# All seventeen down projections of a mixture-of-experts block in three rounded passes, with the hidden rows made in place in four accumulator banks

## What was changed

The down weights join the gate and up weights in `nets_high` and `nets_low` (GpSimd splits all three per net during attention, and the split of eight down weights at once, `split_downs`, goes). In the feed-forward part every down product is three passes. GpSimd now multiplies silu by the expert's weights into `scaled`; VectorE multiplies `scaled` by the up bank and writes the product back into that bank; ScalarE rounds it and VectorE takes the rest, both reading the bank. There are four up banks instead of three. The rounded and low parts of x1T have two buffers, so that those of the next batch are made at steps 14 and 15. The sigmoid is taken from tanh instead of exp and a reciprocal. The down product follows three steps behind, and the fixed steps of norm and router change. The loop body holds two batches.

```diff
-UP_RING = 3
+UP_BANKS = 4
+UP_BANK = [0, 1, 2, 3, 0, 1, 2, 3, 0, 1, 2, 0, 3, 1, 0, 2, 3]
...
-    LAG = 4
-    RING = 6
+    LAG = 3
...
-        ps_route = c.ps_sum
-        ps_out = c.ps_turned
+        ps_route = ps_out = c.ps_turned
...
-        LN_IN, TURN_X1, COPY_X1T, GATE, ROUTE, TURN_COMBINE, COPY_COMBINE = 1, 5, 5, 6, 7, 14, 14
-        COPY_Y, TURN_Y, SUM_Y, LN_OUT = 3, 5, 6, 13
+        IN_STATS, IN_MOMENTS, IN_SCALE, IN_NORM = 0, 1, 2, (4, 5)
+        TURN_X1, COPY_X1T, GATE, SELECT, TURN_COMBINE, COPY_COMBINE = 6, 6, 7, (8, 9, 11), 12, 12
+        SPLIT_X1T = 14
+        r.x1T_high.append(sb("x1T_high_odd", [P, SEQ], F32R))
+        r.x1T_low.append(sb("x1T_low_odd", [P, SEQ], F32R))
+        COPY_Y, TURN_Y, SUM_Y, Y_STATS, Y_MOMENTS, Y_NORM = 2, 3, 3, 6, 7, (12, 13)
...
-                        pool.wait_ge(gated_done, NETS * b + s + 1)
-                        db, n = before(s, RING)
+                        pool.wait_ge(silu_done, NETS * b + s + 1)
+                        db, n = bank_before(s)
...
-                        pool.tensor_tensor(hidden[:, s % RING, :], gated[:, s % UP_RING, :], r.weights[:, e, :],
-                                           ALU.mult).then_inc(hidden_done, 1)
+                        pool.tensor_tensor(scaled[:, UP_BANK[s], :], silu[:, UP_BANK[s], :], r.weights[:, e, :],
+                                           ALU.mult).then_inc(scaled_done, 1)
...
+                act.copy(hidden_high[:, n % SPLIT_RING, :], ps_up[UP_BANK[n]][:]).then_inc(hidden_highs, 1)
...
-                dve.tensor_tensor(hidden_low[:, j % SPLIT_RING, :], hidden[:, n % RING, :],
-                                  hidden_high[:, j % SPLIT_RING, :].bitcast(F32), ALU.subtract
+                dve.tensor_tensor(hidden_low[:, n % SPLIT_RING, :], ps_up[UP_BANK[n]][:],
+                                  hidden_high[:, n % SPLIT_RING, :].bitcast(F32), ALU.subtract
                                   ).then_inc(hidden_split, 1)
...
+            def weigh_up(b, n):
...
+                    dve.wait_ge(scaled_done, EXPERTS * b + n)
+                    src = scaled[:, UP_BANK[n], :]
+                dve.wait_ge(up_ready, NETS * b + n + 1)
+                dve.tensor_tensor(ps_up[UP_BANK[n]][:], src, ps_up[UP_BANK[n]][:], ALU.mult
+                                  ).then_inc(hidden_done, 1)
...
                 for s in range(STEPS):
+                    if s > 0:
+                        weigh_up(b, s - 1)
+                    if s > 1:
+                        split_hidden(b, s - 2)
...
-                    pe.wait_ge(gated_done, NETS * (b + db) + n + 1)
+                    pe.wait_ge(hidden_split, NETS * (b + db) + n + 1)
                 low_weights(1, ps_u)
...
-                elif n % 2 == 1:
...
-                pe.matmul(ps_y[:], nets_down[:, n, :], hidden[:, n % RING, :],
-                          start=n == 0, stop=n == LAST).then_inc(down_done, 1)
+                pe.wait_ge(hidden_highs, NETS * b + n + 1)
+                pe.matmul(ps_y[:], nets_low[:, n, 2, :], high, start=n == 0, stop=False)
+                pe.matmul(ps_y[:], nets_high[:, n, 2, :], high, start=False, stop=False)
+                pe.wait_ge(hidden_split, NETS * b + n + 1)
+                pe.matmul(ps_y[:], nets_high[:, n, 2, :], low, start=False, stop=n == LAST).then_inc(down_done, 1)
...
-        dve.wait_ge(r.decayed, b + 1)
-        dve.tensor_scalar(r.decay1[:], r.decay[:], 1.0, None, ALU.add)
-        dve.drain()
-        dve.reciprocal(r.score[:], r.decay1[:])
+        dve.wait_ge(r.tanh_ready, b + 1)
+        dve.tensor_scalar(r.score[:], r.tanh[:], 0.5, 0.5, ALU.mult, ALU.add)
```

More of the change, by code:

```diff
@@ L136 @@
 NETS = EXPERTS + 1
-SPLITS = EXPERTS // 2
-SPLIT_RING = 4
+NET = 3
+SPLIT_RING = 6
 ROUTE_SCALE = 2.826
@@ L187, in build @@
         f = FirstNet(nc, whole, c)
[L188 to L191, removed]
+        attend = attention(nc, whole, r, c, f, stream, nets_high, nets_low, ident,
+                           x_tiles, xT, w_qkv, w_unit, w_nets, gate_wT, expert_bias, q_rows, k_rows)
+        feed = feed_forward(nc, whole, r, c, f, stream, nets_high, nets_low, ident, out_tiles)
         block = whole.enter_context(nc.Block())
@@ L327, in net_products @@
 def net_products(pe, nets_high, nets_low, r, s, j, dst, with_low=True):
-    pe.matmul(dst[:], nets_low[:, s, j, :], r.x1T_high[:], start=True, stop=False)
-    last = pe.matmul(dst[:], nets_high[:, s, j, :], r.x1T_high[:], start=False, stop=False)
+    pe.matmul(dst[:], nets_low[:, s, j, :], r.x1T_high[0][:], start=True, stop=False)
+    last = pe.matmul(dst[:], nets_high[:, s, j, :], r.x1T_high[0][:], start=False, stop=False)
     if with_low:
-        last = pe.matmul(dst[:], nets_high[:, s, j, :], r.x1T_low[:], start=False, stop=True)
+        last = pe.matmul(dst[:], nets_high[:, s, j, :], r.x1T_low[0][:], start=False, stop=True)
     return last
@@ L376, in add_context, with take_stats, join_stats @@
                        ALU.add).then_inc(c.added, 1)
-def take_moments(dve, r, tile, i):
-    for t in range(TILES):
+def take_stats(dve, r, tile, i, tiles=range(TILES)):
+    for t in tiles:
         dve.bn_stats(r.stats[:, i, t, :], tile(t))
+def join_stats(dve, r, i):
     dve.drain()
@@ L386, in take_moments @@
     last.then_inc(r.moments_ready[i], 1)
+def take_moments(dve, r, tile, i):
+    take_stats(dve, r, tile, i)
+    join_stats(dve, r, i)
 def take_scale(pool, r, b, i):
@@ L396, in take_scale, with normalise, normalise_stream @@
                        ).then_inc(r.scale_ready[i], 1)
-def normalise(dve, r, dst, tile, b, i, done):
+def normalise(dve, r, dst, tile, b, i, done, tiles=range(TILES)):
     dve.wait_ge(r.scale_ready[i], b + 1)
-    for t in range(TILES):
+    for t in tiles:
         last = dve.tensor_scalar(dst[:, t, :], tile(t), r.moments[:, i, t, 0:1], r.scale[:, i, t:t + 1],
                                  ALU.subtract, ALU.mult)
-    last.then_inc(done, 1)
+    if TILES - 1 in tiles:
+        last.then_inc(done, 1)
 def stream_tile(stream, b):
     return lambda t: stream[:, bass.ds(b * TILES + t, 1), :].rearrange("p o d -> p (o d)")
-def normalise_stream(dve, r, stream, b, first):
-    if not first:
+def normalise_stream(dve, r, stream, b, first, tiles=range(TILES)):
+    if not first and 0 in tiles:
         dve.wait_ge(r.x1_turned, b)
         dve.wait_ge(r.x1_kept, b)
-    normalise(dve, r, r.x1, stream_tile(stream, b), b, 0, r.x1_ready)
+    normalise(dve, r, r.x1, stream_tile(stream, b), b, 0, r.x1_ready, tiles)
 def keep_x1(pool, r, stream, b):
@@ L896, in body @@
                                 act.wait_ge(r.x1T_ready, 1)
-                                round_x1T(act, r)
+                                round_x1T(act, r, 0)
                             if i == GATE_AFTER and last:
-                                decay_gates(act, r, small_bank(last, "gate", 0), 0)
+                                halve_tanh(act, r, small_bank(last, "gate", 0), 0)
                             if i == LAST_COMBINE_AFTER and last:
@@ L1185, in before, with bank_before @@
         return (0, n) if n >= 0 else (-1, n + STEPS)
-    def splits(s):
-        n = s - 2
-        return n > 0 and n % 2 == 1
+    def bank_before(s):
+        n = s - 1
+        while UP_BANK[n] != UP_BANK[s]:
+            n -= 1
+        return (0, n) if n >= 0 else (-1, n + NETS)
     with ExitStack() as ctx:
@@ L1257, in body @@
                             pool.wait_ge(r.weights_loaded[e // 4], DMA * (b + 1))
-                        pool.wait_ge(gated_done, NETS * b + s + 1)
-                        db, n = before(s, RING)
+                        pool.wait_ge(silu_done, NETS * b + s + 1)
+                        db, n = bank_before(s)
                         if not (first and db < 0):
-                            pool.wait_ge(down_done, NETS * (b + db) + n + 1)
-                        pool.tensor_tensor(hidden[:, s % RING, :], gated[:, s % UP_RING, :], r.weights[:, e, :],
-                                           ALU.mult).then_inc(hidden_done, 1)
-                    if s == LN_IN and not last:
+                            pool.wait_ge(hidden_done, NETS * (b + db) + n + 1)
+                        pool.tensor_tensor(scaled[:, UP_BANK[s], :], silu[:, UP_BANK[s], :], r.weights[:, e, :],
+                                           ALU.mult).then_inc(scaled_done, 1)
+                    if s == IN_SCALE and not last:
                         take_scale(pool, r, b + 1, 0)
-                    if s == LN_IN + 2 and not last:
+                    if s == IN_NORM[1] + 1 and not last:
                         keep_x1(pool, r, stream, b + 1)
-                    if s == SUM_Y + 1 and not first:
+                    if s == Y_MOMENTS + 1 and not first:
                         take_scale(pool, r, b - 1, 1)
@@ L1285, in round_hidden, with body @@
             def round_hidden(b, n, first):
[L1286 to L1294, removed]
+                act.wait_ge(hidden_done, NETS * b + n + 1)
```

(153 more changed lines are left out.)

109 lines of the change are left out of this document (34 added, 75 removed).

## What the kernel has to compute

```python
x = layernorm(x + attention(x, w_qkv))
scores = sigmoid(x @ gate_w.T)
inds = top_k(scores + expert_bias, 8)
combine = one_hot(inds) * (selected / selected.sum() * 2.826)   # 512 x 16 weights of a batch
hg, hu = x @ w_gate[e].T, x @ w_up[e].T                         # each expert e, 128 x 128 weights
h = silu(hg) * hu
y = sum over e of combine[:, e] * (h @ w_down[e].T)
y = y + (silu(x @ shared_gate.T) * (x @ shared_up.T)) @ shared_down.T
out = layernorm(x + y)
```

## Baseline

| what | value |
|---|---|
| three executions | 691.37, 691.87, 692.74 us (median 691.87) |
| profiled execution, its span | 690.9 us |
| PE (TensorE matmul) busy | 670.3 us, 97% |
| DVE (VectorE) busy | 577.2 us, 84% |
| ACT (ScalarE) busy | 450.8 us, 65% |
| POOL (GpSimd) busy | 359.9 us, 52% |
| chain that ended last, PE's share | 84% |
| attention / feed-forward | until about 368 us / from there to the end |
| GpSimd's product by the weights (L1262), 128 of them | 1488 ns each |
| granted TensorE clock, mean of the span | 0.971 of full speed |

### Its profile

The page is one execution under the profiler, slowest core; times in us unless marked ns, Lnnn a source line. Parts: engine busy times, 40 slices in busy tenths (PEclk is TensorE's granted clock), DMA queues, the critical chain, the costliest instruction groups (busy, mean ns, idle before and its releaser), DMA issues.

```text
span 690.9 us, 13789 instructions
## 1 busy us (share of the span) xinstructions
PE 670.3 (97%) x3632; PEld 373.6 (54%) x3632; DVE 577.2 (84%) x1109; ACT 450.8 (65%) x860; POOL 359.9 (52%) x405
## 2 busy tenths in 40 slices
PE   7899999999999999999999999999999999999995
PEld 3333343443433443334335777777777777777773
DVE  7979999999999999999954777978788797978564
ACT  2277888888889898888897545445454545445431
POOL 3042533526335253344335867766766867766673
PEclk8579999999999999999999999999999999999998
DMA  5344242423324142251305041140606032150601
GB/s 166 105 155 139 93 157 67 142 69 102 114 84 133 61 137 79 84 161 32 113 3 225 21 197 50 56 205 0 260 0 259 1 144 116 37 222 0 261 0 31
DMA packets 33368, 73.98 MB, mean 107 GB/s; under 512 B 3616, under 2 KB 13088, under 8 KB 29120
## 3 DMA queue, kind: packets, MB, share of 16 engines
q1 hardware_dynamic: 32528, 71.46, 29.5%
q0 software_dynamic: 816, 2.23, 1.1%
HBM read 57.69 MB, written 15.47 MB: 106 GB/s over the span
## 4 chain that ended last, share of the span: by engine, by line
PE 84%; DVE 9%; issue 2%; POOL 2%; ACT 2%; DVEq 0%; POOLq 0%; ACTq 0%
PE ps_sum L1021 16%; PE ps_bank L1001 11%; PE ps_bank L1420 10%; PE ps_k L1454 9%; DVE maxima L921 8%; PE ps_k L1420 7%; PE ps_bank L1417 5%; PE ps_k L1008 5%; PE ps_k L1417 4%; PE ps_turned L1001 4%; PE ps_k L1450 2%; PE ps_k L1447 2%; PE ps_k L1448 2%; PE ps_turned L1049 1%; PE ps_bank L1049 1%
## 5 line engine op out<-in xcount | busy, mean ns | idle before, releaser
L875 ACT ACTIVATE probs<-ps_k 128x512 f32<-128x512 f32 x500 | 265.6, 604 | 46.1 <-PE ps_k L1008 43.3
L921 DVE TENSOR_REDUCE maxima<-ps_bank 128x1 f32<-128x512 f32 x384 | 245.5, 682 | 19.5 <-PE ps_bank L1001 13.1
L1262 POOL TENSOR_TENSOR hidden<-gated,weights 128x512 f32<-128x512 f32 x128 | 188.3, 1488 | 92.7 <-DVE gated L1371 82.3
L1008 PE MATMUL ps_k<-q_aug,k_aug 32*128 32x512 f32 x500 | 161.7, 491 | 0.6
L1001 PE MATMUL ps_bank<-k_aug,q_aug 32*128 32x512 f32 x384 | 138.2, 499 | 6.2 <-DVE maxima L921 4.7
L1021 PE MATMUL ps_sum<-probs,v_ones 128*32 128x512 f32 x1024 | 138.2, 612 | 0.3 <-ACT probs L875 0.3
L1001 PEld LDWEIGHTS ps_bank<-k_aug,q_aug 32*128 32x128 f32 x384 | 57.3, 191 | 108.9 <-DVE maxima L921 84.2
L732 POOL TENSOR_TENSOR shift<-shift_raw,ones 16x128 fp32r<-16x128 f32 x31 | 13.9, 447 | 186.4 <-ACT shift_raw L840 186.4
L1307 ACT ACTIVATE silu<-ps_k 128x512 f32<-128x512 f32 x64 | 38.3, 598 | 80.8 <-PE ps_k L1420 80.6
L921 DVE TENSOR_REDUCE maxima<-ps_turned 128x1 f32<-128x512 f32 x128 | 86.9, 679 | 2.2 <-PE ps_bank L1001 1.9
L1371 DVE TENSOR_TENSOR gated<-silu,ps_bank 128x512 f32<-128x512 f32 x80 | 53.6, 683 | 30.2 <-PE ps_bank L1420 16.5
(11 more groups left out here) (150 smaller groups left out, 939.9 us busy)
## 6 DMA issues: line engine op xcount, KB each, us to landing
weights<-combine_rows SPq DMA_DIRECT2D x32, 1024.0 KB, 7.8
k_aug<-k_rows SPq DMA_DIRECT2D x31, 256.0 KB, 2.6
q_aug<-q_rows SPq DMA_DIRECT2D x31, 256.0 KB, 3.0
q_rows<-qk_high SPq DMA_DIRECT2D x16, 256.0 KB, 2.9
k_rows<-qk_high SPq DMA_DIRECT2D x16, 256.0 KB, 3.1
net_raw<-w_nets POOLq DMA_DIRECT2D x17, 128.0 KB, 2.4
xT_sb<-xT SPq DMA_DIRECT2D x8, 256.0 KB, 2.9
q_rows<-qk_low SPq DMA_DIRECT2D x8, 256.0 KB, 3.0
```

The costliest lines, as they stand in the source:

```text
L875: act.activation(probs[:, t, h, :], score_slot(i, last)[:], ACT.Exp, scale=ATT_SCALE).then_inc(exp_done, 1)
L921: dve.tensor_reduce(maxima[:, parity, TILES * h + t:TILES * h + t + 1], bank("q", (i - UNIT * AHEAD) % SCORES)[:], AX_X, ALU.max).then_inc ...
L1008: return pe.matmul(score_slot(i, last)[:], k_aug[rows, g, t * P:(t + 1) * P], q_aug[rows, g, :], start=True, stop=True).then_inc(scores_k, 1)
L1262: pool.tensor_tensor(hidden[:, s % RING, :], gated[:, s % UP_RING, :], r.weights[:, e, :], ALU.mult).then_inc(hidden_done, 1)
```

## Forecast, written ahead of the run

The prediction took TensorE to bound the feed-forward part, busy all 39.00 us of a batch period. It summed 691.9 - 12.2 + 5 to about 684.5 us, 8 times in 10 between 678.5 and 694.

## On the chip

The edit cost 0.62% of the run time.

The change makes the kernel slightly slower: 696.63 us median of 7 executions (694.72 to 697.26), against 691.6 us for the kernel before in the same measurement (689.85 to 692.74). The ratio is 1.0062, with a 95% interval of 1.0048 to 1.0076. The prediction was 684.5 us, with a range of 678.5 to 694. The profiled execution after has a span of 694.9 us against 690.9.

A forecast was written before the change was run, and what follows sets the result against it.

The forecast's parts named there:

- what TensorE saves: Feed-forward down products: nine even nets at 0.69 instead of 0.86 us save 1.53 us a batch, 12.2 us in all.
- VectorE's sizes: Feed-forward products and splits on VectorE with one operand in a bank: 0.683 us each, 34 operations adding 23.2 us.
- its sum: VectorE's batch period: 10.8 us left after removals plus 23.2 gives 34.0 us, fitting TensorE's period of 37.5.
- two readings: VectorE operations read from the profile: a split from shared memory at 1164 ns, the last router part at 1.29 us.
- the term for TensorE's waits: Router and held banks, around steps 11 and 12: TensorE waits 0.5 to 0.8 us a batch, about 5 us back.
- The way to slower that the prediction named: VectorE falls behind; TensorE waits 2.5 us a batch for banks and router, giving 700 us; chance of slower 0.19.
- The allowance of one microsecond for tables and the end: Tanh tables and a slightly longer end of the kernel may cost another microsecond.

## Review

### Why the prediction was wrong

**Right: what TensorE saves.** The prediction put three passes, 0.69 us, in place of one float32 product, 0.86 us, for nine down products, 1.53 us a batch and 12.2 us in all. After the change every down product is three passes of 0.23 us, and a batch's 153 passes at 0.232 us take 35.5 us, where the kernel before needed about 1.5 us more.

**Right: VectorE's sizes; its sum and two readings were not.** Products and splits with one operand in a bank were priced at 0.683 us each; they took 0.69 and 0.68. Their sum with the rest was put at 34.0 us a period, and VectorE was busy 32.24 us in 40.05: the recorded lengths that were added up overlap, as two such operations in a row start 0.60 us apart (526.07 and 526.67). Two numbers were read as the sizes of operations and held waiting for GpSimd as well. The split of the kernel before, 1164 ns in the mean of a period, varied (min/median/max ns):

```profile
L1353 DVE TENSOR_TENSOR hidden_low<-hidden,hidden_high x59: 675/1155/1782, 401.5 to 679.3; 128x512 fp32r<-128x512 f32 x59
```

One that began 0.23 us before GpSimd's product took 0.68 us (at 496.29), one that began 0.43 us inside it 1.41 us (at 509.09). The router's operation of 1.29 us ended about 0.08 us behind a GpSimd product in every middle batch, took 0.87 us after the change, and 0.21 us in a kernel with the router placed a step later, where it began after that product had ended.

**Wrong: the term for TensorE's waits.** The prediction allowed "0.5 to 0.8 us a batch", at the router and the banks around steps 11 and 12, and expected a gain of about 7 us. That wait is there: 0.45 to 0.54 us in each middle batch, for the bank at step 11. But the waits and the short breaks behind them take about 2.4 us a batch (39.87 us against 39.02 less 1.53): 1.0 to 1.1 at step 17, 0.5 at step 11, 0.2 at step 3 for the copy of y, the rest in breaks of 0.1 to 0.3 us. The largest of these had no term in the sum. The period became 39.87 us instead of 39.02, six times over; the first and last batches, with fewer waits, gave some of it back. The way to slower that the prediction named, 2.5 us a batch lost while VectorE falls behind, had nearly the right size and the wrong cause for its larger part.

**The main cause: a wait for a store moved into the middle of ScalarE's list.** The change makes the next batch's rounded x1T at step 14 instead of at the batch's end, and the wait for the last result's store, which stood in front of that operation, moved with it. At step 14 the store has just been issued, at 521.03 us in the batch shown, and ScalarE stood idle for 1.38 us until it had landed. In the kernel before, the same wait cost 0.4 us at the end of the step list and TensorE lost nothing by it. Now the silu of net 15 came late, then GpSimd's product, then VectorE's product of net 15; the split of net 14, whose input was ready 1.6 us earlier, stood behind that product in VectorE's list, and TensorE waited 1.0 to 1.1 us for it in each of six batches. With this one wait put back to step 17 and all else of the change kept, the kernel took 690.34 us instead of 696.63: 0.9952 of the kernel before (0.9928 to 0.9977), where the change as it stood was 1.0062. The period fell to 38.93 us. So the wait accounts for the whole slowdown and hid a gain of about half a per cent.

The store takes 2.3 us from its issue to its landing (the median of eight; 2.4 us in the batch shown). The Trainium skill, DMA: Bandwidth & Descriptors, section "Anatomy of one DMA — SWDGE (gpsimd) path", puts the fixed part of one DMA at about 2.0 us, most of it the receipt of the write. That figure is for DMAs that GpSimd issues; this store was issued on SyncE's queue, and its 2.3 us, with the data moved, lie near it.

**The shorter lag matters only behind a late split.** The change's down product follows three steps behind instead of four, which was a rival for the wait at step 17. With the store's wait put back and the lag of three steps kept, that wait was gone, so three steps are enough for a split that is not late. With the last three down products one step later and the store's wait left in place, the kernel took 691.95 us, level with the kernel before (0.9976 to 1.0007): one more step of lag hid most of the delay, and a wait of about 0.8 us moved to the next batch's first up product, which needs the bank that the same split holds.

**What is still missing of the 12 us that the cheaper down products were to save.** Even with the store's wait put back the kernel is about 6 us above the predicted 684.5. In that kernel TensorE still loses about 1.4 us a batch, so that a middle batch keeps 0.1 us of the 1.53 saved (38.93 us against 39.02) and most of the gain lies in the first and last batches: the six periods between them are together 0.5 us shorter than in the kernel before. Attempts at the wait at step 11 show why it is hard to remove. With another order of the banks alone the kernel took 701.16 us: TensorE no longer waited for a bank at step 11, and waited about 0.8 us at step 12 for the router's result instead. The last router operation then started inside GpSimd's product and ended with it, taking 1.05 us instead of 0.23. With the store's wait at step 17 and the router loosened by a step, the wait at step 11 went and the time was 691.43 us, no better than 690.34; the operation took 0.95 us.

The longer operation agrees with the Trainium skill, SBUF — State Buffer, section "SBUF: two separate sides": it says that a VectorE operation with two operands in SBUF and a GpSimd operation that reads SBUF lock each other out for a whole instruction. The traces agree: 0.226 us grew to 0.95 to 1.1 us, and in all six middle batches of both kernels the operation began inside a GpSimd product and ended about 0.08 us behind it.

Whether VectorE's load in the middle of the batch sets a floor for this layout, or another order of the steps would reach it, is open; no run tests it.

**Small terms.** The allowance of one microsecond for tables and the end was named and then left out of the sum (691.9 - 12.2 + 5 is 684.7). For tables it was not needed: ScalarE loads its table twice in the whole run, 1.28 us each, and no load stands around tanh, where the kernel before loaded two per batch in the feed-forward part.

### What to carry to other kernels

When an operation moves to an earlier step, read every wait that moves with it and ask how long ago its event was issued at the new place; a wait that guards another buffer can stay where it was. In an in-order list the damage lands on what stands behind the late item, here a split that had its input, so look for the item ahead and not for the one that is waited for. Saved TensorE time counts only as far as the engines behind it keep step, and relaxing one wait is to be tried together with the next one in line: here more lag for the down products, another order of the banks and a looser router each handed part of the wait on. An operation's mean time in a profile can hold waiting on another engine; its shortest and longest times show that.

### What the runs showed of the hardware that was not expected

VectorE's product of one bank by an SBUF tensor, written back into the same bank, takes 0.69 us, the same as the product written to SBUF in the kernel before (0.68). A 128x64 operation of VectorE on SBUF operands took 0.226 us or 0.95 to 1.1 us, depending on whether it met GpSimd's product. After the change GpSimd's product began 0.30 us after that operation (516.68 against 516.38), with the other banks 0.26 us before it (517.80 against 518.06): a shift of about half a microsecond was enough to switch from one to the other. The 128x512 split varied too: 0.68 to 1.78 us with both operands in SBUF, 0.68 to 0.69 us with one of them in a bank.
